# Expert weights copied once to bf16 in DRAM, and gathered from that copy, in an attention and mixture-of-experts block on eight cores

## The diff under test

A scratch tensor `we_d` of bf16 in DRAM takes a copy of `wr`. GpSimd issues 16 transfers from DRAM to DRAM with a cast, one for each expert: ten in stage 1, at tiles 33, 36, ... 60, and six in stage 2, at steps 3, 10, ... 38. A copy first waits until the copy four before it has landed. Before the first gather, at step 48, GpSimd waits for the last four copies. All gathers of expert weights read `we_d` in place of `wr`; they write the same buffers.

```diff
+    we_d = scratch("we_d", [16 * 128, 6144])
...
+        def copy_expert(x):
+            if x >= 4:
+                w.wait_ge("expert", x - 4)
+            g.dma_start(out=we_d[x * 128:(x + 1) * 128, :], in_=wr[x * 128:(x + 1) * 128, :]).then_inc(
+                *count(f"expert_copy{x % 4}", "expert", x, by=16))
+
         for t in range(NT):
             if t < NO:
                 add_bias(t)
             sum_keys(t)
+            if t >= 33 and (t - 33) % 3 == 0 and (t - 33) // 3 < 10:
+                copy_expert((t - 33) // 3)
...
             g.indirect_dma_start(
-                out=wrb[j % NW].ap(), out_offset=None, in_=wr,
+                out=wrb[j % NW].ap(), out_offset=None, in_=we_d,
                 in_offset=bass.IndirectOffsetOnAxis(ap=widx.ap()[:, t:t + 1], axis=0),
...
         for n in range(NG * 8):
             if n % 8 == 7:
                 w.wait_ge("q", n)
+            if n % 7 == 3 and n // 7 < 6:
+                w.wait_ge("q", n)
+                copy_expert(10 + n // 7)
...
             if n == 48:
+                for k in range(4):
+                    w.wait_ge("expert", 12 + k)
                 gather_weights(0)
```

## The program it belongs to

```python
# branch s: linear attention (16 heads of 64), then an MLP
h = layer_norm(xn); q, k, v = split(h @ qkv_w.T)
q = elu(q) + 1; k = elu(k) + 1
kv = einsum('bhnd,bhne->bhde', k, v); ksum = sum(k, axis=n)
attn = (q @ kv) / (q . ksum + 1e-6)
y = xn + attn @ proj_w.T + proj_b
s = y + gelu(layer_norm(y) @ fc1_w.T + fc1_b) @ fc2_w.T + fc2_b
# branch ffn: 2 shared experts (512 wide), 16 routed experts (256 wide), top 2 of 16
out = sum over shared experts of (silu(xn @ wg_s) * (xn @ wu_s)) @ wd_s
w, idx = top_k(softmax(xn @ router_w), 2); w = w / (sum(w) + 1e-9)
comb = sum(one_hot(idx, 16) * w)
out = out + einsum('tem,emd->td', silu(xn @ wg_r) * (xn @ wu_r) * comb, wd_r)
```

## Where the time went without the edit

| | us |
|---|---|
| time before, median of 3 (2329.59 to 2331.65) | 2330.46 |
| time of the profiled execution | 2325.36 |
| its span, core 7, the slowest | 2323.8 |
| spans of all cores | 2295.4 to 2323.8 |
| PE busy | 2219.8 (96%) |
| DVE busy | 1049.1 (45%) |
| ACT busy | 858.8 (37%) |
| POOL busy | 517.5 (22%) |

### Its profile

The page is one execution under the profiler, slowest core; times in us unless marked ns, Lnnn a source line. Parts: engine busy times, 40 slices in busy tenths (PEclk is TensorE's granted clock), DMA queues, the critical chain, the costliest instruction groups (busy, mean ns, idle before and its releaser), DMA issues.

```text
span 2323.8 us, 36023 instructions; the slowest of 8 cores (2295.4 to 2323.8 us)
## 1 busy us (share of the span) xinstructions
PE 2219.8 (96%) x13322; PEld 1122.6 (48%) x13322; DVE 1049.1 (45%) x1582; ACT 858.8 (37%) x1256; POOL 517.5 (22%) x378
## 2 busy tenths in 40 slices
PE   5799999999999999899999997999999999999998
PEld 2344444444444356566666663444444444444443
DVE  5787889974788732222222221141322223141404
ACT  6666544442655433333333332222222131313030
POOL 2555422230000022222322221121111111120202
PEclk9999999999999999999999998999999999999999
DMA  7876522236596675858364757932222313141402
GB/s 231 241 224 211 158 63 73 64 55 104 123 191 186 204 162 142 201 142 195 97 159 116 154 115 168 179 110 73 91 82 82 108 56 111 53 130 36 143 37 91
DMA packets 189293, 299.76 MB, mean 129 GB/s; under 512 B 89216, under 2 KB 97664, under 8 KB 185792
## 3 DMA queue, kind: packets, MB, share of 16 engines
q1 hardware_dynamic: 153504, 201.96, 28.2%
q0 software_dynamic: 35616, 95.50, 21.0%
HBM read 434.25 MB, written 96.21 MB: 228 GB/s over the span
## 4 chain that ended last, share of the span: by engine, by line
PE 83%; DVE 8%; DMA 5%; issue 2%; ACT 1%; SPq 0%; DVEq 0%; POOL 0%; POOLq 0%; ACTq 0%
PE ps L844 19%; PE ps L861 19%; PE ps L758 9%; PE ps L577 6%; PE ps L802 6%; PE ps L548 5%; PE ps L678 5%; PE ps L727 4%; PE ps L771 4%; DMA wrb<-wr,widx 4%; PE ps L813 3%; DVE bst L892 2%; PE ps L791 1%; DVE kp L926 1%; DVE fk L934 1%
## 5 line engine op out<-in xcount | busy, mean ns | idle before, releaser
L844 PE MATMUL ps<-h2t,fc 128*128 128x512 bf16 x2048 | 443.3, 379 | 0.3 <-DVE sh L1297 0.3
L861 PE MATMUL ps<-fc,ge 128*128 128x512 bf16 x2048 | 443.3, 379 | 0.0
L844 PEld LDWEIGHTS ps<-h2t,fc 128*128 128x128 bf16 x2048 | 200.4, 98 | 242.1 <-issue 0.7
L861 PEld LDWEIGHTS ps<-fc,ge 128*128 128x128 bf16 x2048 | 200.4, 98 | 241.6
L1566 ACT ACTIVATE ge<-ps,f1c 128x512 bf16<-128x512 f32 x256 | 175.8, 687 | 295.1 <-PE ps L844 295.1
L577 PE MATMUL ps<-fk,xr 128*128 128x512 bf16 x1024 | 232.2, 381 | 10.8 <-DVE accf L949 6.5
L548 PE MATMUL ps<-wk,xts 128*128 128x512 bf16 x992 | 225.5, 381 | 0.0
L1349 DVE SCALAR_TENSOR_TENSOR th<-th,acc 128x1024 f32<-128x1024 f32 x32 | 39.1, 1222 | 359.3 <-ACT th L1577 359.3
L1595 POOL TENSOR_TENSOR ksacc<-ksacc,fk 128x1024 f32<-128x1024 f32 x63 | 134.2, 2130 | 269.4 <-DVE fk L934 264.2
L1637 POOL DMA_INDIRECT wrb<-wr,widx x79 | 79.0, 1000 | 495.7 <-PE ps L791 373.5
L802 PE MATMUL ps<-xgt,wrb 128*128 128x128 bf16 x2528 | 158.4, 222 | 26.5 <-DMA wrb<-wr,widx 25.5
(11 more groups left out here) (180 smaller groups left out, 2679.1 us busy)
## 6 DMA issues: line engine op xcount, KB each, us to landing
xb<-x SPq DMA_DIRECT2D x64, 512.0 KB, 4.6
yr_d<-yr SPq DMA_DIRECT2D x79, 256.0 KB, 3.0
xo<-x SPq DMA_DIRECT2D x32, 512.0 KB, 4.4
out<-xo SPq DMA_DIRECT2D x32, 512.0 KB, 2.8
xn_d<-xn SPq DMA_DIRECT2D x32, 256.0 KB, 5.0
xr_d<-xr SPq DMA_DIRECT2D x32, 256.0 KB, 5.1
xt_d<-xts SPq DMA_DIRECT2D x32, 256.0 KB, 5.3
xp_d<-xpb SPq DMA_DIRECT2D x32, 256.0 KB, 2.2
```

Of the source, the lines that this page charges most:

```text
L844: last = t.matmul(pb[m % 4], fc1[c].ap()[:, o * 128:o * 128 + 128], h2t.ap()[:, c * 512:(c + 1) * 512], start=c == 0, stop=c == 7)
L861: last = t.matmul(PS[2 + i % 2][:, h * 512:(h + 1) * 512], ge[k].ap()[:, q * 128:q * 128 + 128], fc2[k // 4].ap()[:, k % 4 * D + h * 512:k ...
```

## Measured

The edit cost 2.4% of the run time.

| | before | after |
|---|---|---|
| undisturbed runs beside each other, us | 2329.59 to 2331.65 | 2378.1, 2385.0, 2403.8 |
| median of all runs, us | 2331.06 | 2394.4 |
| ratio, 95% interval | | 1.0235 (1.0185 to 1.0285) |
| spans of the cores in the profiled run, us | 2295.4 to 2323.8 | 2328.6 to 2376.5 |
| expert stage starts at, mean of 8 cores, us | 828.7 | 881.6 |

The kernel became slower by 2.35%.

A forecast was written before the change was run, and what follows sets the result against it. TensorE was taken to set the end, with only gather waits and clock lost behind them to win: about 20 us gained less 5 us for late loads, net 15 us, so 2315 us, range 2305 to 2333.

The forecast's parts named there:

- the gathers' gain: Expert stage, core 7: waits for weight gathers and clock lost behind them shrink, about 20 us together.
- two short waits: Expert stage: gather waits of 6.1 us at 945 to 965 and 3.4 us at 1075 to 1100, predicted to go.
- the long one behind four loads of fc1: Expert stage: 17.0 us gather wait at 1392 to 1412, to gain about 7 us and keep some 10 us.
- the charge of 5 us for late loads in stage 2: Cost set against the gain of about 20 us for loads made late by the added copies: 5 us, net 15 us.
- The reason given for the small charge: Copies fill the queues, but residual rows and token groups are loaded three buffers ahead, so 5 us was charged.
- The other side: Stage 2 loads and stores fall behind six copies, TensorE waits 25 to 30 us, clock falls: about 2338 us, slower 0.15.

## Looking back

### Why the prediction was wrong

**The main cause.** Six copies of expert weights, 3.1 MB read and 1.5 MB written each, were laid into stage 2, whose DMA engines were already busy for 0.6 to 0.8 of the time (from 650 to 700 us for 0.95 to 1.06, by core). The loads and stores of stage 2 then came late, TensorE waited for the residual add 51.5 us in the mean of the cores and not 4.6 us, and everything behind it started 52.9 us later. With these six copies alone, and the expert stage gathering float32 weights as before, the kernel took 2384.5 to 2404.0 us, as slow as with the whole change (2378.1 to 2403.8 us). With all 16 copies in stage 1, from its tile 15 on, the wait for the residual add was back at 3.1 us; the kernel still took 2348.6 to 2349.7 us, as TensorE now lost time in stage 1.

**The gain was forecast well.** The prediction took the gathers' gain at about 20 us on core 7: two short waits would go, and the long one behind four loads of fc1 would keep some 10 us. On core 7 the expert stage shrank from 597.1 to 574.6 us, by 22.5 us, and one wait of 7.2 us was left. The gathers issued there from 780 to 862 us landed after 8.5 to 11.8 us, 9.7 us in the median, where the prediction had estimated 7 to 9. In the mean of the cores the stage shrank by 11.0 us.

**The ten copies of the second half of stage 1 were free.** TensorE was as busy there as before (239.5 and 238.1 us of 250 on core 6), at a DMA share that rose from about 0.22 to about 0.7. It was right to count nothing for them. Its limit was near: with all 16 copies in this stretch the kernel took 2347.1 to 2350.9 us, with waits of 13.5 to 27.3 us for the cross products of stage 1, 6.5 us before, and a new one of 17.4 to 20.7 us for the first token group of stage 2.

**The step that failed is the charge of 5 us for late loads in stage 2.** It measured 52.9 us in the mean of the cores, and 76.5 us on core 6, which became the slowest: 68.2 us more wait for the residual add, and 8.3 us beside it, in windows where the granted clock stood at 0.67 to 0.85. The reason given for the small charge was that residual rows and token groups are loaded three buffers ahead, though the prediction did say that the copies fill the queues. Three buffers of residual rows are three tiles of 7.45 us, the distance of the stores of h in SyncE's queue, so some 22 us; two delays went beyond that.

- The loads are not issued ahead when their queue is held. All loads and stores of stage 2 stand in SyncE's queue in program order, and the transposing load of a token group holds that queue while it is issued. On core 6 this took 3.9 us with nothing of GpSimd's queue beside it, 10.4 and 10.9 us beside one load of shared weights, and 23.5 and 61.9 us with the copies. In the 61.9 us no residual row was loaded and TensorE waited 45.6 us. The trace before had the sign: the same instruction grew from 4 to 11 us (13 us on core 7) where a single float32 weight load ran beside it. The prediction looked at the landing times of loads and not at the time for which their issue held the queue.
- Loads also took longer to land by themselves. Residual rows landed after at most 12.1 to 13.8 us before and at most 28.3 to 35.4 us after. With plain loads in place of the transposing ones single loads still took 34.2 and 40.1 us on the slowest core, the second of them issued only 4.0 us after its buffer had come free, against at most 22.3 us on any core in the same kernel without copies.

**What each part is worth.** With the transposing loads replaced by plain ones and all copies kept, the kernel took 2340.5 to 2351.2 us, and the expert stage started 35.2 us later than in the same kernel without copies, whose time was that of before (ratio 1.0007, 0.9995 to 1.0019). So of the 52.9 us some 18 us in the mean go with the held queue, and 35 us with loads that come late of themselves (the core spans of several runs, 2356.2 us in the mean with the whole change and 2333.8 us with plain loads, put the part of the held queue at 22 us); on the slowest core, which sets the time, the held queue counts for more, as the time fell from 2378 to 2404 us down to 2341 to 2351 us. The loss is not a matter of whole copies coming at once: cut into 24 pieces of 32 rows, one in every second step, the six copies still made the kernel take 2373.2 to 2396.1 us.

The Trainium skill, page "DMA: Bandwidth & Descriptors", section "Issuing engines are not separate DMA queues", says that transfers started by the scalar, sync or GpSimd engine all run on the same 16 DMA engines and interleave. The trace agrees: GpSimd's copies and SyncE's loads have separate queues, and the residual rows landed after up to 32.1 us on core 6, against at most 13.1 us before.

**The other side was seen and priced too low.** The prediction named this mechanism as the strongest way to a slower kernel, at about 2338 us from 25 to 30 us of wait, and gave it a chance of 0.15. The waits were 27.5 to 73.6 us by core. The chance rested on buffers that were counted. A rough sum of DMA time, an estimate, would have warned: a float32 gather, which moves as much as a copy, landed in 13.6 us on a quiet queue before, so one copy every 25 us is a share of some 0.54 (13.6 / 25), on top of the 0.81 that stood there from 600 to 700 us on core 7: 1.35, above every share that the windows of core 6 then showed (1.21 at most). By the same sum the ten copies, one in some 24 us at a share of 0.22, come to 0.8, and were free; 16 in that stretch, one in some 17 us, come to 1.0, and cost. It is a warning and no threshold: before the change a share of 0.95 to 1.06 from 650 to 700 us cost nothing, at a clock of 1.00 on every core. The prediction read the share of stage 2 as 0.81 and then 0.62 to 0.67; on core 7 the 0.81 was made up of 0.57 and 1.04, and 0.68 and 0.59 followed in the 50 us windows to 800 us.

**The cores drift apart.** Before, the expert stage started at 823.6 to 833.4 us on the eight cores; after, at 858.4 to 905.4 us. Core 7, which the prediction kept among the slowest, became the fastest in the profiled run. The time is that of the unluckiest core, so a cost that depends on how transfers meet counts by its worst case, while the gain of 22.5 us on core 7 was of no use, as core 7 itself started the stage 27.3 us later and another core was then the slowest.

What stays open is why a transposing load beside a copy held the queue for 23.5 us in one place and 61.9 us in another. It is not for the bytes alone: for 30 us late in the long hold the DMA engines read as busy for 1.11 of their time and moved 48 GB/s, against 201 GB/s at 1.13 around a hold of 10.9 us before the change; and the copy that was issued in the hold took 46.7 us to land, against 17.4 us in the median, so both sides were slow together. Whether the cast, the way from DRAM to DRAM, or the eight cores copying at once makes it so was not tried. Cheaper ways to have the bf16 copy, such as fewer bytes or another producer, were not tried.

### What to carry to other kernels

A transfer that is on nobody's path still takes DMA time from those that are: before adding one, divide its duration on a quiet queue by the time between two of them and add that to the DMA share of the very stretch, and where the sum comes to 1 or more, price the loads there by what their buffers cover. Look in the issuing queue for instructions whose own issue time grows with the load, since everything behind them in that queue comes late however many buffers it has. Look also at the GB/s beside the DMA share: a high share can go with little moved. Cutting the six copies into small pieces did not help here, and a stretch at a share of 0.2 took ten copies for nothing and not 16.

### What the runs showed of the hardware

- The issue of one transposing load of a 1 MB token group held SyncE's queue for 3.9 to 13.3 us on the eight cores before the change from 600 us on, and for up to 61.9 us with the whole change (71.7 us with the six copies alone); the issue of a plain load of a group took 0.4 to 1.0 us with the same copies beside it.
- For 30 us late in the hold of 61.9 us the DMA engines moved 48 GB/s at a share of 1.11; around a hold of 10.9 us without copies they moved 201 GB/s at 1.13.
- A copy of 3.1 MB float32 to 1.5 MB bf16 within DRAM landed after 17.4 us in the median on the slowest core of the changed kernel, and after 19.5 us on the slowest core with all copies in stage 1. With one such copy under way, a 256 KB store of stage 1 took 16 to 20 us and not 2 to 5 us.
- The store so took up to seven times as long beside one copy from another queue, at a DMA share of 0.95 (200 to 300 us in the run with all copies in stage 1).
